# Every engine's order written out call by call, and ScalarE making most of the outer products

**Trace summary.** One profiled execution on the slowest core, in us unless ns is written; L12 is line 12 of the kernel. 1 busy time (PEld: TensorE's weight loads), 2 busy tenths in 40 slices (PEclk: granted clock), 3 DMA queues, 4 the chain that ended last, 5 costly groups with the idle time before them and its releaser, 6 DMA issues.

```text
span 98.9 us, 1908 instructions; the slowest of 8 cores (95.1 to 98.9 us)
## 1 busy us (share of the span) xinstructions
PE 89.5 (90%) x669; PEld 68.7 (69%) x669; DVE 72.6 (73%) x230; ACT 38.1 (39%) x108; POOL 42.6 (43%) x70
## 2 busy tenths in 40 slices
PE   6996999999998999999999898997959779999960
PEld 2434488788887899888788667886837468787730
DVE  5013314787787898878667799789999999559971
ACT  1400004443534434353424663453239776234100
POOL 7300100000095000000003239999999999659920
PEclk9999579999999999999999999999999999999999
DMA  2899984000000000000000000000000000000001
GB/s 40 143 254 256 306 265 184 7 0 0 3 0 0 3 0 7 0 0 0 0 0 0 7 0 0 0 3 0 0 0 10 0 0 0 0 7 0 0 0 53
DMA packets 1683, 3.83 MB, mean 39 GB/s; under 512 B 221, under 2 KB 1006, under 8 KB 1674
## 3 DMA queue, kind: packets, MB, share of 16 engines
q1 hardware_dynamic: 1152, 3.28, 12.0%
q10 hardware_dynamic: 522, 0.44, 1.7%
HBM read 3.58 MB, written 0.13 MB: 38 GB/s over the span
## 4 chain that ended last, share of the span: by engine, by line
PE 60%; DVE 25%; issue 6%; ACTq 6%; ACT 1%; DVEq 0%
PE bank L277 58%; DVE V L917 14%; DVE ES L703 2%; ACTq L993 2%; PE bank L411 1%; ACTq L994 1%; DVE E L250 1%; DVE XN L632 1%; DVE WXG L629 1%; ACTq L995 1%; DVE HI L256 1%; DVE inv L835 1%; DVE TRI L629 1%; DVE adec L629 1%; ACT HI L982 1%
## 5 line engine op out<-in xcount | busy, mean ns | idle before, releaser
L917 DVE TENSOR_TENSOR_SCAN V<-bank,HI 128x128 f32<-128x128 f32 x64 | 22.1, 399 | 2.6 <-PE bank L277 2.5
L256 POOL TENSOR_TENSOR HI<-V,CR 128x256 f32<-128x256 f32 x30 | 21.9, 761 | 2.0 <-DVE V L917 2.0
L277 PE MATMUL bank<-TRI,E 128*128 128x128 f32 x128 | 17.6, 281 | 1.2 <-DVE E L250 1.2
L277 PEld LDWEIGHTS bank<-TRI,E 128*128 128x128 f32 x128 | 15.9, 191 | 3.5 <-issue 1.8
L982 ACT ACTIVATE HI<-bank 128x512 f32<-128x512 f32 x16 | 9.5, 595 | 14.5 <-PE bank L277 14.5
L277 PE MATMUL bank<-idle 128*128 128x512 bf16 x29 | 11.1, 541 | 1.0 <-DVE idle L634 1.0
L1159 POOL TENSOR_SCALAR root_of<-mv 128x1 f32<-128x1 f32 x2 | 0.5, 256 | 22.5 <-DVE mv L793 22.4
L277 PE MATMUL bank<-Y,BITS 128*128 128x512 bf16 x32 | 9.9, 380 | 0.3 <-ACT HI L982 0.3
L277 PE MATMUL bank<-XC,W 128*128 128x128 f32 x44 | 9.1, 288 | 0.0
L277 PE MATMUL bank<-RI,L 68*128 68x256 f32 x32 | 8.8, 397 | 0.1
L703 DVE TENSOR_REDUCE ES<-bank 128x64 f32<-128x256 f32 x16 | 6.8, 425 | 2.6 <-PE bank L277 2.4
(11 more groups left out here) (162 smaller groups left out, 172.6 us busy)
## 6 DMA issues: line engine op xcount, KB each, us to landing
ROWS<-rows SPq DMA_DIRECT2D x1, 912.0 KB, 13.7
W<-w SPq DMA_DIRECT2D x1, 608.0 KB, 11.6
W<-w SPq DMA_DIRECT2D x1, 576.0 KB, 8.5
W<-w SPq DMA_DIRECT2D x1, 512.0 KB, 12.4
W<-w SPq DMA_DIRECT2D x1, 384.0 KB, 6.0
ADJ<-adj ACTq DMA_DIRECT2D x1, 128.0 KB, 6.2
XT<-xT ACTq DMA_DIRECT2D x1, 128.0 KB, 10.0
outT<-OUT SPq DMA_DIRECT2D x2, 64.0 KB, 1.5
```

What stands on the lines that cost most here:

```text
L256: return e.tensor_tensor(HI[:, u, own].rearrange("p (g t) -> p g t", g=groups), V[:, u % NV, own].rearrange("p (g t) -> p g t", g=groups), ...
L277: return nc.tensor.matmul(o, a, b, start=start, stop=stop, **k)
L917: x = nc.vector.tensor_tensor_scan(V[:, u % NV, gs], bank[u % NBANKS][:, gs], HI[:, u, gs], 0.0, ALU.max, ALU.min)
```

**Starting point.**

| what | us |
|---|---|
| kernel, median of 3 runs | 100.03 (99.45 to 100.33) |
| profiled execution, its own time | 100.73 |
| span of its slowest core (core 4) | 98.9 |
| spans of all cores | 95.1 to 98.9 |
| busy: TensorE, VectorE, GpSimd, ScalarE | 89.5, 72.6, 42.6, 38.1 |

**Reference program.**

```python
# x: (16, 128, 128); every core has B = 2 of the 16 batches
# part 1: four attention steps over the same tokens (slots n = step * 2 + batch, 8 slots)
for t in range(4):
    pl = lin(x_loc, w_pl); pc = lin(xc, w_pc)
    x_joint = concatenate([x_loc, xc, pl * pc])
    q = lin(x_joint, w_q); k = lin(x_joint, w_k) * gk; v = lin(x_joint, w_v) * gv
    edge_score[i, j] = (q @ w1[type])[i] + (k @ w2[type])[j]     # type = adj[i, j] in 1..4, else masked
    prob = softmax(leaky_relu(edge_score))
    x_ctx = lin(concatenate([xc, prob @ v]), w_mu)
x = x + lin(concatenate([x_loc, x_ctx]), w_cb)
# part 2: a state-space block, 256 channels, 16 states, 128 tokens
xr, g = split(x @ W_in.T); xc = silu(conv4(xr + t_emb))
xn = (xc - mean) / sqrt(var + 1e-5) * ln_g + ln_b
Bm, Cm, dt = split(xn @ W_xproj.T); dt = tanh(dt @ W_dt.T + b_dt) * 0.01
Ad = 1 + dt * A;  Bd = Bm * minimum(norm(xn), 1)
h = clip(h * Ad + Bd * xn, -10, 10)         # per state, channel; in order of the tokens
y = sum_over_states(C * h) + D * xn
out = x + (y * silu(g)) @ W_out.T
```

**Patch.**

`e_engine` gives the outer products anew: VectorE keeps units 0 and 8 (it had 0, 2, 8, 9, 10), GpSimd has 1, 2 and 3 (it had 1 and 3 to 7), and ScalarE has 4 to 7 and 9 to 15 (it had 11 to 15). Batch 1's capped norm goes into its input weights `BT`, so that its triangle is the constant one. The two bf16 casts of batch 1 are made by ScalarE. The scan signals in halves, GpSimd weights each half of a unit as it comes, and the last unit's first half. Helpers are split so that each call is one operation or few, and all loops of the four engines become lists of calls.

```diff
 WARM = (8, 8, 2, 6, 5)
-ACT_UNITS = 11
+ACT_FIRST = (4, 9)
...
         BCR = sb("BCR", [NST, B, 2 * S])
-        TRI = sb("TRI", [P, B, S])
+        TRI = sb("TRI", [P, S])
...
         def e_engine(u):
 
-            if u >= ACT_UNITS:
+            if ACT_FIRST[u // UPB] <= u:
                 return "act"
-            return "dve" if u in (0, 2, 8, 9, 10) else "pool"
+            return "dve" if u in (0, 8) else "pool"
 
         E_ORDER = {k: [u for u in range(UNITS) if e_engine(u) == k] for k in ("act", "pool", "dve")}
 
         def wait_e(eng, u):
             k = e_engine(u)
             if k == "act":
-                eng.wait_ge(s["e_act_ready"], NST)
+                eng.wait_ge(s["e_act_ready"], NST * (u // UPB + 1))
             elif k == "pool":
                 eng.wait_ge(s["e_pool_ready"], E_ORDER[k].index(u) + 1)
             else:
...
             b4 = BT[:, b, 0:NST].rearrange("p (o n q) -> p o n q", o=1, q=1).broadcast_to((P, groups, NST, CG))
             return e.tensor_tensor(E[:, u, first * P:(first + groups) * P].rearrange("p (g n c) -> p g n c", n=NST, c=CG),
                                    x4, b4, ALU.mult)
+
+        def triangle(b):
+
+            return TRI[:] if b == 0 else w("tri")
 
         def weighted(e, u, first=0, groups=GU):
 
...
                 k = u % NBANKS
                 if u >= NBANKS:
-                    pe.wait_ge(s["v_ready"], u - NBANKS + 1)
+                    pe.wait_ge(s["v_ready"], 2 * (u - NBANKS + 1))
                 elif u < B:
                     pe.wait_ge(s["gate_ready"], u + 1)
                 if u > 0:
                     wait_e(pe, u)
-                if u % UPB == 0:
-                    pe.wait_ge(s["tri_ready"], u // UPB + 1)
+                if u == 0:
+                    pe.wait_ge(s["tri_ready"], 1)
                 for g in range(GU):
                     if u == 0 and g == 0:
                         pe.wait_ge(s["e_dve_ready"], 1)
                     elif u == 0 and g == GU // 2:
                         wait_e(pe, u)
-                    mm(bank[k][:, g * S:(g + 1) * S], E[:, u, g * P:(g + 1) * P], TRI[:, u // UPB, :], g == 0, False)
+                    mm(bank[k][:, g * S:(g + 1) * S], E[:, u, g * P:(g + 1) * P], triangle(u // UPB), g == 0, False)
                 if u == 0:
...
 
                 b, c, j = u // UPB, u % UPB // GU, u % GU
-                if u < UNITS - 1:
-                    pe.wait_ge(s["q_ready"], 2 * (u + 1))
-                else:
-                    pe.wait_ge(s["q_last_ready"], 1)
+                pe.wait_ge(s["q_ready"], 2 * (u + 1) if u < UNITS - 1 else 2 * u + 1)
                 for g in range(GU):
...
-            def running_sums(b):
-
-                v.wait_ge(s["norm_ready"], b + 1)
-                ts(TRI[:, b, :], w("tri"), root_y[:, 1, b:b + 1], None, ALU.mult).then_inc(s["tri_ready"], 1)
+            def running_sums():
+
+                v.wait_ge(s["norm_ready"], 1)
+                ts(TRI[:], w("tri"), root_y[:, 1, 0:1], None, ALU.mult).then_inc(s["tri_ready"], 1)
...
                 v.wait_ge(s["inv_turned"], b + 1)
                 v.wait_ge(s["prj_ready"], b + 1)
-                tt(BT[:, b, :], PRJ[:, b, 0:NST], bank[4 + b][:, 384:384 + NST], ALU.mult).then_inc(s["bt_ready"], 1)
+                if b == 0:
+                    tt(BT[:, b, :], PRJ[:, b, 0:NST], bank[4 + b][:, 384:384 + NST], ALU.mult).then_inc(s["bt_ready"], 1)
+                else:
+                    v.wait_ge(s["norm_ready"], b + 1)
+                    stt(BT[:, b, :], PRJ[:, b, 0:NST], root_y[:, 1, b:b + 1], bank[4 + b][:, 384:384 + NST], ALU.mult, ALU.mult).then_inc(s["bt_ready"], 1)
...
                 x = nc.vector.tensor_tensor_scan(V[:, u % NV, gs], bank[u % NBANKS][:, gs], HI[:, u, gs], 0.0, ALU.max, ALU.min)
-                if g == GU - 1:
+                if g % 2 == 1:
                     x.then_inc(s["v_ready"], 1)
 
-            v.wait_ge(s["rows_loaded"], 16)
-
-            last = SLOTS - 1
-            inverse_sums(last)
-            probabilities(last)
+            def last_weighting():
+
+                v.wait_ge(s["v_ready"], 2 * UNITS)
...
-            def outer_state(b, n):
-
-                o = E[:, ACT_UNITS:UNITS, :].rearrange("p u (g n c) -> p (u g) n c", n=NST, c=CG)[:, :, n, :]
-                return a_(o, XN[:, b, (ACT_UNITS - b * UPB) * GU * CG:].rearrange("p (g c) -> p g c", c=CG), ACT.Copy, scale=BT[:, b, n:n + 1])
-
-            side = {0: lambda: keep_rows(0), 1: lambda: keep_weights(0), 2: lambda: step_size(1), 3: lambda: squares(1), 6: lambda: keep_rows(1), 7: lambda: keep_weights(1)}
-            for u in range(UNITS):
-                upper(u)
-                if u in side:
-                    side[u]()
-                if 6 <= u < 10:
-                    if u == 6:
-                        act.wait_ge(s["bt_ready"], B)
-                    for n in range((u - 6) * NST // 4, (u - 5) * NST // 4):
-                        outer_state(1, n).then_inc(s["e_act_ready"], 1)
+            def outer_states(b, a):
+
+                if a == 0:
+                    act.wait_ge(s["bt_ready"], b + 1)
+                    act.wait_ge(s["xn_ready"], b + 1)
+                for n in (a, a + 1):
+                    o = E[:, ACT_FIRST[b]:(b + 1) * UPB, :].rearrange("p u (g n c) -> p (u g) n c", n=NST, c=CG)[:, :, n, :]
+                    a_(o, XN[:, b, (ACT_FIRST[b] - b * UPB) * GU * CG:].rearrange("p (g c) -> p g c", c=CG), ACT.Copy, scale=BT[:, b, n:n + 1]
+                       ).then_inc(s["e_act_ready"], 1)
+
+            def first_part(b):
+
+                act.wait_ge(s["inv_ready"], b + 1)
+                a_(p1[:, b, :], inv[:, b, :], ACT.Copy).then_inc(s["p1_ready"], 1)
+
+            def second_part(b):
+
+                act.wait_ge(s["rest_ready"], b + 1)
+                a_(p2[:, b, :], rest[:, b, :], ACT.Copy).then_inc(s["p2_ready"], 1)
...
+            def weighting(u, part):
+
+                if u % UPB == 0 and part == 0:
+                    pool.wait_ge(s["cr_ready"], u // UPB + 1)
+                pool.wait_ge(s["v_ready"], 2 * u + part + 1)
+                weighted(nc.gpsimd, u, part * (GU // 2), GU // 2).then_inc(s["q_ready"], 1)
```

More of the change, by code:

```diff
@@ L572, in project_out @@
                     x.then_inc(s["out_product"], 1)
[L575 to L578, removed]
+            third_part(0)
+            edge_masks(0)
+            first_rows(0)
+            second_rows(0)
+            third_rows(0)
+            value_tokens(0, 0)
+            first_rows(1)
+            third_part(1)
+            second_rows(1)
+            scores(0, 0)
+            scores(0, 1)
@@ new lines, in _ @@
+            value_tokens(0, 1)
+            third_rows(1)
+            value_tokens(0, 2)
+            value_tokens(1, 0)
+            first_rows(2)
+            edge_masks(1)
+            value_tokens(1, 1)
+            values(0)
+            scores(1, 0)
+            scores(1, 1)
+            turn(0)
+            kept_context(0)
+            value_tokens(1, 2)
+            context(0)
+            edge_masks(2)
+            values(1)
+            third_part(2)
+            first_rows(3)
+            second_rows(2)
@@ new lines, in _ @@
+            step_fold(0)
+            step_fold(1)
+            third_rows(2)
+            kept_context(1)
+            value_tokens(2, 0)
+            turn(1)
+            value_tokens(2, 1)
+            scores(2, 0)
+            context(1)
+            scores(2, 1)
+            value_tokens(2, 2)
+            third_part(3)
+            first_rows(4)
+            final_fold(0)
+            second_rows(3)
+            edge_masks(3)
+            third_rows(3)
+            value_tokens(3, 0)
+            values(2)
@@ new lines, in _ @@
+            final_fold(1)
+            scores(3, 0)
+            scores(3, 1)
+            value_tokens(3, 1)
+            turn(2)
+            value_tokens(3, 2)
+            kept_context(2)
+            kept_context(3)
+            context(2)
+            first_rows(5)
+            values(3)
+            edge_masks(4)
+            third_part(4)
+            second_rows(4)
+            gain(0)
+            turn(3)
+            third_rows(4)
+            value_tokens(4, 0)
+            context(3)
@@ new lines, in _ @@
+            value_tokens(4, 1)
+            scores(4, 0)
+            third_part(5)
+            scores(4, 1)
+            value_tokens(4, 2)
+            second_rows(5)
+            third_rows(5)
+            offsets(0)
+            value_tokens(5, 0)
+            value_tokens(5, 1)
+            value_tokens(5, 2)
+            values(4)
+            edge_masks(5)
+            gain(1)
+            scores(5, 0)
+            turn(4)
+            scores(5, 1)
+            kept_context(4)
+            context(4)
@@ new lines, in _ @@
+            edge_masks(6)
+            first_rows(6)
+            third_part(6)
+            offsets(1)
+            values(5)
+            second_rows(6)
+            third_rows(6)
```

(254 more changed lines are left out.)

485 lines of the change are left out of this document (263 added, 222 removed).

**Effect.** Faster: a run takes 3.6% less time than it did.

The kernel after takes 96.17 us (median of 4 runs, 96.06 to 98.36), beside 99.74 us for the kernel before on the same chip: a ratio of 0.9635, with a 95% interval of 0.9562 to 0.9708. The forecast was 95.8 us.

The account below looks back on a forecast made before the run. The prediction took VectorE and GpSimd to limit the scan units and TensorE the attention steps; 100.0 less 3.2 us in the scan stage and 1.0 in the attention steps gave 95.8 us, 8 times in 10 between 92.5 and 99.3.

Parts of the forecast that it names:

- the scan stage: The 16 units of scans between 62 and 95 us: 3.2 us saved, as not all 4.1 us off VectorE come through.
- the attention steps: Ahead of the scans, only call order changes: products no longer queue behind one late operand, an estimated 1.0 us saved.
- VectorE and GpSimd pace the units: In the scan units both engines are the limit, each busy for all 10.00 us from 70 to 80 us.
- 4.1 us come off VectorE: In the scan units VectorE loses three outer products (2.4 us), batch 1's scaled triangle (0.77) and two casts (0.9).
- this term (3.2 us): GpSimd loses outer products of units 4 to 7 and takes unit 2: three fewer calls of 1.07 us, 3.2 us.
- TensorE's beat: In the scan units, TensorE's 1.33 us a unit without collecting products takes over part of the stretch.
- ScalarE has room for six more microseconds: ScalarE's added outer products, about 6 us, fit its idle time in sum but fill it from 58 to 68 us.
- The way to the other side: Unit 4 waits for ScalarE's 16 products, TensorE for lagging GpSimd: 5 us of waits, 101.5 us; slower had chance 0.07.

**Why the prediction was right, and in which steps it was not.**

The forecast was 95.8 us, and 96.17 was measured, inside the range of 92.5 to 99.3. The direction and the cause were right. That the sum came so close is partly luck: it had 3.2 us from the scan stage and 1.0 us from the attention steps. Measured on cores at a clock of 0.99 or more, the stretch from the first scan to the end became 5.0 us shorter (34.84 to 29.87), and the one ahead of it 1.2 to 1.4 us longer, and the two misses nearly cancel. The steps:

**VectorE and GpSimd pace the units, and taking outer products off them shortens the stretch: right, and it is the main cause.** With the outer products, the scaled triangle and the casts back on VectorE and GpSimd, and the new order of calls kept, the kernel took 99.48 us. From the first joint product to the last result it then took 79.8 us, against 76.6 us with the work moved and 80.4 before. So the moved work brings 3.1 us and the new order without it 0.7. The whole difference of 3.1 us lies behind the first scan (33.0 against 29.9 us on all eight cores). The chain of waits ran over VectorE's outer products and scans before, up to 77.95 us; it is TensorE alone for the last 26.5 us of the kernel after. TensorE was idle for 4.2 us between the first scan and the end before, and for 0.6 after.

**4.1 us come off VectorE, all of one kind: the sum went by one engine and held terms that pay nothing.** The forecast counted three outer products (2.4 us), the scaled triangle of batch 1 (0.77) and the casts (0.9) alike, and then cut the total to 3.2 by estimate. With the triangle and the casts alone back on VectorE the time from the first joint product to the last result is still 76.6 us; once the outer products are gone TensorE is the limit, and these calls, 1.1 us long there, fit beside it. Of the three outer products, that of unit 2 (0.67 us at 60.70 us on core 4, where the first scan comes at 62.16) stands ahead of the stretch and not inside it, and putting it back did not delay the first scan (46.8 us after the first joint product in both kernels). The two inside take 1.65 us before. What fits the 3.1 us is GpSimd: with the work put back, the chain of waits runs over GpSimd from 56.3 to 73.8 us, and the outer products on it take 5.37 us against 2.27 in the kernel after. The forecast had this term (3.2 us) and did not put it into the sum. No run parts the two engines, so how the 3.1 us divide between them is not shown. That TensorE's beat would take over was said; it took over wholly, with TensorE busy for 29.2 of 29.9 us, or 1.83 us a unit where the forecast had 1.33 without the collecting products.

**ScalarE has room for six more microseconds: right.** Sixteen calls of 128 elements take 0.32 us each in a row (1.27 for four) and sixteen of 224 take 0.40 (1.59 for four), 11.5 us together where 5.5 were before. The Trainium skill, "ScalarE: Activation LUTs", section What ACT_TABLE_LOAD costs, gives 186 ns + 0.833 ns an element and some 93 ns more for a per-partition operand; an estimate from it is 386 ns for 128 elements. The trace agrees: the shortest of these calls, which overlap in a row, took 384 ns from its start to its end.

**1.0 us in the attention steps: about right as work, but the chain to the first unit takes it back.** With the attention slots in the loops' order the kernel is 0.9 us longer on its best core, all of it ahead of the first scan; two value products that this also moves ahead of a convolution may be part of it. Against the kernel before, the decay's inverse is reached 0.5 to 0.7 us earlier. Yet from there to the first scan 7.45 us pass instead of 5.52, which the forecast had at nothing, so the first scan comes 1.2 to 1.4 us later than before. The new order carries batch 1's norm, projection and convolution ahead of unit 0's scans. Restoring the old order of the last slot and of that chain's convolution changed nothing (76.6 us), so batch 1's convolution was not the limit; by the rows it is VectorE's own order, which ends the chain of inverse products 4.4 us after the inverse starts instead of 1.7, but no run tried that alone.

**The order of the units brings 1.8 us, a term that the forecast had at nothing.** With the moved work put back and the new order kept, the first scan to the end takes 33.0 us against 34.8 before. TensorE's idle time in that stretch is 2.7 us then, where it was 4.2. Which calls of the new order bring this was not tried.

**The way to the other side was real, and it lies in where ScalarE's calls and TensorE's transposes stand.** The forecast priced at 101.5 us a kernel in which unit 4 waits for all sixteen ScalarE products and TensorE for a lagging GpSimd. With the same work moved but the loops kept, the kernel took 103.45 us, 1.0342 times the one before (1.0103 to 1.0580). TensorE waited 2.14 us for ScalarE at unit 4, the transposes of batch 1's decay stood behind it, and VectorE waited 4.2 us for them. With the two transposes ahead of unit 4 it took 101.99 us. In the kernel after ScalarE is done 0.4 us before TensorE reaches unit 4. So the two halves of the change are not a sum: the order alone brings 0.7 us, the moved work alone costs 3.3 to 3.7, both bring 3.5 to 3.8 on four of the five cores at clock 1.000. It was one placing of ScalarE's calls in the loops that was tried; a better one may exist.

**What to carry to other kernels.**

Price work on an engine only up to the point where the next engine becomes the limit: here the 4.2 us in which TensorE stood idle between the first scan and the end were the budget, the outer products and the new order used all but 0.6 of it, and the small items taken off beside them brought nothing. When work moves to an engine that serves others in order, look at what queues behind its consumer: a wait of 2.1 us for one late operand became one of 4.2 us on the next engine, as an unrelated transpose stood behind it. Split the time where a stage begins, even when the total fits the forecast: here 5.0 us gained in the units hid 1.2 to 1.4 us lost ahead of them.

**What the runs showed of the hardware.**

**A small VectorE operation can take five times as long beside GpSimd.** The 16-element `adec` operation takes 0.17 us in the chain to unit 0. The same operation of batch 1 took 0.71 us in the kernel before while GpSimd made outer products, 0.93 us in the kernel with the work put back, beside the same, and 0.17 us at the same place of the kernel after, where GpSimd's outer products are over. The norm `XN`, which reads two tensors in SBUF, took 0.48 us alone and 1.28 beside GpSimd's outer products. The scans, which read one bank and one SBUF tensor, took 0.41 us in both company and quiet. VectorE in the kernel with the work put back, and in the kernel after, core 0 both:

```profile
60.63 0.93 DVE L788 TENSOR_SCALAR adec<-tha 128x16 f32<-128x16 f32 x1
```

```profile
58.16 1.28 DVE L791 SCALAR_TENSOR_TENSOR XN<-CEN,root_y,ROWS 128x256 f32<-128x256 f32 x1 [0.46 <-POOL root_y L1520]
...
61.13 0.17 DVE L788 TENSOR_SCALAR adec<-tha 128x16 f32<-128x16 f32 x1
```

ScalarE's outer products in pairs took 0.68 us with GpSimd's beside them (58.80 us, core 0 of the kernel after) and 0.68 us without (55.78 us).

The Trainium skill, "SBUF — State Buffer", section Who interferes with whom, says that VectorE and GpSimd share one pair of ports, that a VectorE operation with two SBUF inputs, or `tensor_scalar` in a two-port mode, can meet GpSimd there while one with a single SBUF input outside those modes does not, and that PE and ACT never wait on anyone. These rows agree for the three kinds of VectorE operation and for ScalarE. So an outer product moved from GpSimd to ScalarE also takes a neighbour away from VectorE.

**TensorE's clock fell after a wait of 2.1 us, and the cost is more than the wait.** With the work moved and the loops kept, TensorE was idle 2.14 us ahead of unit 4; the eight records of that unit's sum then took 1.64 us against 1.05 in full swing, and the four skip products 1.06 against 0.61, which is the lower level of 1.2 GHz. Its granted clock was 0.53 from 68 to 70 us and back at 1.00 from 70 us on. In the kernel before TensorE was idle for 2.4 us between 68 and 78 us, in waits of which the longest was 1.16 us, and the granted clock stayed at 1.00. Over 10 us on core 0 it was 0.92 in the kernel with the work moved and the loops kept:

```profile
58.00:68.00 10.00, 7.43 (x48) 5.69 (x48) 6.35 (x20) 7.22 (x23) 7.59 (x13) 0.92 0.00 1
```
